# A node table of 16 numbers per row in place of 24, with the source's attention terms computed per chunk

**Trace summary.** How to read it: one execution, slowest core, us unless ns; L and a number is a source line. 1 busy time by engine, 2 the same in 40 slices (tenths; PEclk the granted TensorE clock), 3 DMA queues, 4 the chain that set the end, 5 groups by cost and what they waited for, 6 DMA issues and landing times. The chain is left out here.

```text
span 5422.5 us, 70779 instructions
## 1 busy us (share of the span) xinstructions
PE 2529.1 (47%) x28363; PEld 1881.4 (35%) x28363; DVE 2283.1 (42%) x4912; ACT 1251.7 (23%) x2843; POOL 2611.9 (48%) x2593
## 2 busy tenths in 40 slices
PE   5888988875999689993431211212212122100000
PEld 5788888874222467772220110101101011000000
DVE  8967666678444767871121110111101101111037
ACT  2444444432444445661010000000000000000000
POOL 0000000000645301327777777777777777777764
PEclk8989999985988788995555555555555555555555
DMA  1033333231877250002121111111111111111124
GB/s 33 6 41 41 41 41 41 41 41 26 174 163 175 60 8 10 11 12 57 32 38 21 31 31 19 31 21 31 31 19 31 24 27 31 19 29 21 16 52 121
DMA packets 317239, 230.07 MB, mean 42 GB/s; under 512 B 177821, under 2 KB 264654, under 8 KB 314638
## 3 DMA queue, kind: packets, MB, share of 16 engines
q1 hardware_dynamic: 213326, 179.40, 16.2%
q0 software_dynamic: 82016, 33.49, 6.5%
q10 hardware_dynamic: 21632, 13.63, 1.0%
HBM read 153.62 MB, written 72.71 MB: 42 GB/s over the span
## 5 line engine op out<-in xcount | busy, mean ns | idle before, releaser
L402 PE MATMUL bank<-arena 64*64 64x64 f32 (+13 forms) x26246 | 2274.3, 286 | 2094.1 <-DVE arena L1322 1017.0
L402 PEld LDWEIGHTS bank<-arena 64*64 64x64 f32 (+5 forms) x26246 | 1649.7, 163 | 2722.0 <-DVE arena L1322 1040.6
L390 POOL DMA_INDIRECT arena<-node_table,arena x2048 | 2060.9, 1006 | 624.1 <-issue 624.1
L1333 DVE COPY arena<-arena 128x4 f32<-128x4 f32 x32 | 6.4, 199 | 2228.4 <-DMA arena<-node_table,arena 2228.4
L896 ACT ACTIVATE arena<-arena 128x512 f32<-128x512 f32 x32 | 20.1, 629 | 2459.4 <-DVE arena L1341 2459.4
L367 POOL MEMSET arena<- 128x512 f32 x1 | 0.5, 529 | 1204.4 <-DVE h_res L1067 1204.4
L382 POOL DMA_INDIRECT edge_dst_terms<-arena,start_idx x128 | 126.0, 985 | 524.8 <-DVE h_res L1307 376.5
L402 PE MATMUL bank<-ident,arena 128*128 128x128 f32 (+2 forms) x2048 | 260.1, 290 | 76.6 <-DVE arena L1215 37.9
L402 PEld LDWEIGHTS bank<-ident,arena 128*128 128x128 f32 (+2 forms) x2048 | 226.1, 168 | 95.0 <-DVE arena L1215 38.0
L1204 DVE TENSOR_TENSOR arena<-arena 128x512 f32<-128x512 f32 x256 | 171.4, 691 | 179.9 <-DMA arena<-gate_rows 88.5
L371 POOL DMA_INDIRECT arena<-row_pivots,pivot_row_idx x128 | 133.8, 1045 | 218.4 <-DVE pivot_row_idx L1176 126.8
(11 more groups left out here) (357 smaller groups left out, 2651.3 us busy)
## 6 DMA issues: line engine op xcount, KB each, us to landing
arena<-gate_rows SPq DMA_DIRECT2D x256, 256.0 KB, 6.3
arena<-node_table,arena POOLq DMA_INDIRECT x2048, 2.4
sums_sorted<-arena SPq DMA_DIRECT2D x32, 768.0 KB, 3.4
expert_out<-arena SPq DMA_DIRECT2D x64, 256.0 KB, 4.0
arena<-expert_out SPq DMA_DIRECT2D x16, 1024.0 KB, 5.8
sort_exchange<-arena SPq DMA_DIRECT2D x14, 1024.0 KB, 4.3
arena<-in_x_dram ACTq DMA_DIRECT2D x36, 256.0 KB, 3.9
edge_dst_terms<-arena SPq DMA_DIRECT2D x1, 4096.0 KB, 13.4
```

Of the source, the lines that this page charges most:

```text
L390: G.indirect_dma_start(out=rch[:,j%NB,c,:],out_offset=None,in_=tbl, in_offset=bass.IndirectOffsetOnAxis(ap=gidx[:,j*CW+c:j*CW+c+1],axis=0) ...
L402: mm=lambda o,a,b,st=True,sp_=True: nc.tensor.matmul(o,a,b,start=st,stop=sp_,skip_group_check=True)
```

**Timings so far.**

| | us |
|---|---|
| median of 3 runs | 5413.38 |
| lowest, highest | 5411.36, 5430.06 |
| profiled execution's own time | 5424.25 |
| its span | 5422.5 |
| POOL busy | 2611.9 (48%) |
| DVE busy | 2283.1 (42%) |
| PE busy | 2529.1 (47%) |
| ACT busy | 1251.7 (23%) |
| edge gathers, first to last start | 2478.3 to 5162.0 |
| DVE busy in 3300 to 4000 | 117.83 of 700.00 |
| POOL busy in 3300 to 4000 | 538.18 of 700.00 |

**Task.**

```python
M = 16384                                    # nodes; 262144 edges
h = (x_flat @ W_gat).reshape(M, 4, 4)        # heads x experts: 16 numbers per node
a_src = (h * att_src).sum(-1)                # 4 numbers per node
a_dst = (h * att_dst).sum(-1)
e = leaky_relu(a_src[src] + a_dst[dst], 0.2) # src, dst: the edges and a loop per node
e_max = segment_max(e, dst)
ee = exp(e - e_max[dst])
alpha = ee / (segment_sum(ee, dst)[dst] + 1e-16)
agg = segment_sum(h[src] * alpha[:, :, None], dst) + b_gat
# layer norm, mean over heads, top 2 of 4 experts, softmax weights, experts' outputs added
```

**Modification.** The table's rows shrink from 24 numbers to 16 (h alone). The gathers write 16 of the 24 places of each edge in the chunk buffer. Per chunk VectorE multiplies the gathered 64x16 numbers by the source's attention weights into a new tile `hm` and sums them in fours into `ee`, then adds the destination's terms in place. The first edge's destination terms are computed from its row too. The node terms themselves are still computed as before, for the destination and for the nodes' own loops.

```diff
--- before.py
+++ after.py
@@ -68,7 +68,7 @@
         pt=lambda n,s,d=F32: ctx.enter_context(nc.psum_tensor(n,s,d))
         sem=lambda n: ctx.enter_context(nc.semaphore(n))
         dram=lambda n,s,d=F32: nc.dram_tensor(n,s,d,kind="Internal").ap()
-        xTd=dram("xT_d",(32*D,512)); tbl=dram("node_table",(M,ROW)); yd=dram("expert_out",(M,4*D))
+        xTd=dram("xT_d",(32*D,512)); tbl=dram("node_table",(M,16)); yd=dram("expert_out",(M,4*D))
         keys_d=dram("sorted_keys",(NE,)); sort_d=dram("sort_exchange",(NE,)); piv_d=dram("row_pivots",(P,RC//64)); first_d=dram("row_firsts",(P,))
         ep_d=dram("end_positions",(M+1,)); ad_e=dram("edge_dst_terms",(NE,4)); gates_d=dram("gate_rows",(4,8,8,512)); sums_d=dram("sums_sorted",(NE,ROW))
         H=sb("h_res",[P,NT,D]); ident=sb("ident",[P,P]); ones_f=sb("ones_f",[P,P])
@@ -103,7 +103,7 @@
         rowx=late([3,20]); crow=late([2,20]); fixr=late([ROW]); fixw=late([2,4]); dst0=late([ROW]); cT=late([5,P]); cM=late([P+1]); cS=late([P+1]); zfill=bump(11400,C0)([512])
         land2=bump(D0,TOTAL)([NT,32]); land3=land2.rearrange("p t w -> p (t w)").rearrange("p (t w) -> p t w",w=64); same=bump(D0,TOTAL)([RC])
         strm=bump(C0,D0); adx=strm([RC,4]); rch=strm([NB*CW,ROW]).rearrange("p (s c) f -> p s c f",s=NB)
-        ee=strm([CW,4]); mm_=strm([CW+1,4]); xe=strm([2*CW,4]).rearrange("p (k c) f -> p k c f",k=2); carry=strm([2,ROW])
+        ee=strm([CW,4]); mm_=strm([CW+1,4]); xe=strm([2*CW,4]).rearrange("p (k c) f -> p k c f",k=2); carry=strm([2,ROW]); hm=strm([CW,16])
         s_ld=sem("edges_loaded"); s_const=sem("constants_ready"); s_v=sem("dve_step"); s_key=sem("keys_ready")
         s_sd=sem("sort_block_ready"); s_st=sem("sort_block_stored"); s_sl=sem("sort_block_loaded")
         s_ks=sem("keys_stored"); s_fr=sem("row_firsts_loaded"); s_i2=sem("search_indices_ready"); s_l2=sem("pivots_gathered"); s_l3=sem("blocks_gathered")
@@ -297,7 +297,7 @@
                 if k%2:
                     j=k//2
                     sp.wait_ge(s_gtm,j+1)
-                    sp.dma_start(t4[:,8*j:8*j+8,:],nodeG[:,8*j:8*j+8,:]).then_inc(s_tst,16)
+                    sp.dma_start(t4[:,8*j:8*j+8,:],nodeG[:,8*j:8*j+8,0:16]).then_inc(s_tst,16)
             sp.wait_ge(s_xst,32*GI); sp.wait_ge(s_tst,16*GI)
 
             def y_load(i):
@@ -383,11 +383,11 @@
                     in_=nodeG[:,t,20:24],in_offset=None,bounds_check=NE-1,oob_is_err=False).then_inc(s_ads,16)
             for B in AL: need(pool,B,A_STEPS,AI-1,"dve:h","act:oTs","pe:pj")
             pool.wait_ge(s_tst,16*GI); pool.wait_ge(s_xst,32*GI); pool.wait_ge(s_gn,2*GI); pool.wait_ge(s_gx,2*GI)
-            G.indirect_dma_start(out=dst0,out_offset=None,in_=tbl,in_offset=bass.IndirectOffsetOnAxis(ap=didx[:,0:1],axis=0)).then_inc(s_d0,16)
+            G.indirect_dma_start(out=dst0[:,0:16],out_offset=None,in_=tbl,in_offset=bass.IndirectOffsetOnAxis(ap=didx[:,0:1],axis=0)).then_inc(s_d0,16)
             for j in range(NCH):
                 if j>=NB: pool.wait_ge(s_sst[j%NB],16*(j//NB))
                 for c in range(CW):
-                    G.indirect_dma_start(out=rch[:,j%NB,c,:],out_offset=None,in_=tbl,
+                    G.indirect_dma_start(out=rch[:,j%NB,c,0:16],out_offset=None,in_=tbl,
                         in_offset=bass.IndirectOffsetOnAxis(ap=gidx[:,j*CW+c:j*CW+c+1],axis=0)).then_inc(s_gat[j%NB],16)
             for k in range(NB): pool.wait_ge(s_sst[k],16*len(range(k,NCH,NB)))
             G.indirect_dma_start(out=fixr,out_offset=None,in_=sums_d,in_offset=bass.IndirectOffsetOnAxis(ap=fidx[:,0:1],axis=0)).then_inc(s_fg,16)
@@ -1325,13 +1325,16 @@
                 c0=j*CW; cs=slice(c0,c0+CW); b=j%2; R=rch[:,j%NB,:,:]
                 if j==0:
                     dve.wait_ge(s_adl,16); dve.wait_ge(s_d0,16)
-                    lk(V.tensor_copy(adx[:,0,:],dst0[:,20:24]))
+                    lk(V.tensor_tensor(dst0[:,0:16],dst0[:,0:16],gatt[:,1,:],ALU.mult))
+                    lk(V.tensor_reduce(adx[:,0,:],dst0[:,0:16].rearrange("p (g e) -> p g e",g=4),AX.X,ALU.add))
                 for f in range(4):
                     last=V.tensor_tensor_scan(adx[:,cs,f],cont[:,cs],adx[:,cs,f],0.0 if j==0 else adx[:,c0-1,f:f+1],ALU.mult,ALU.add)
                 lk(last)
                 dve.wait_ge(s_gat[j%NB],16*CW*(j//NB+1))
                 V.tensor_copy(mm_[:,0,:],carry[:,1-b,20:24])
-                lk(V.tensor_tensor(ee,R[:,:,16:20],adx[:,cs,:],ALU.add))
+                lk(V.tensor_tensor(hm,R[:,:,0:16],gatt[:,0,:].unsqueeze(1).broadcast_to((P,CW,16)),ALU.mult))
+                lk(V.tensor_reduce(ee,hm.rearrange("p c (g e) -> p c g e",g=4),AX.X,ALU.add))
+                lk(V.tensor_tensor(ee,ee,adx[:,cs,:],ALU.add))
                 lk(V.scalar_tensor_tensor(out=ee,in0=ee,scalar=0.2,in1=ee,op0=ALU.mult,op1=ALU.max))
                 for f in range(4):
                     last=V.tensor_tensor_scan(mm_[:,1:CW+1,f],neg[:,cs],ee[:,:,f],carry[:,1-b,20+f:21+f],ALU.add,ALU.max)
```

**Effect.** The edit hardly moved the run time (+0.45%).

| | before | after |
|---|---|---|
| median us (13 runs each, in the same comparison) | 5430.06 | 5451.18 |
| lowest to highest | 5411.36 to 5441.51 | 5442.74 to 5465.34 |
| profiled execution's own time | 5424.25 | 5433.25 |
| span | 5422.5 | 5431.5 |
| DVE busy | 2283.1 | 2359.6 |

The ratio is 1.0045, with a 95% interval of 1.0031 to 1.0058: about 24 us slower (the two medians are 21 us apart). The two profiled executions are 9.0 us apart, so this one pair of traces holds only a part of the difference.

What follows compares the result with a forecast made beforehand. GpSimd's issuing of row gathers was taken to set the pace in the changed stage. 5413.4 us before, plus 22 for held gathers and 2.5 for the last chunk, gave about 5438 us, 8 in 10 between 5412 and 5468.

Steps and rivals of the forecast that it cites:

- within 0.5%: Whole kernel: the time stays within 0.5% of that before; chance 0.48.
- slower: Whole kernel: the time grows by over 0.5%; chance 0.47.
- the starting point: Whole kernel: the time before the change, taken as 5413.4 us, to which the added terms were summed.
- The pace by the issue of gathers: Gather stage: GpSimd's issuing of row gathers sets the pace, 0.94 us each with 0.30 us before the next.
- nothing saved by shorter rows: Gather issue: cost goes by rows, not bytes, so 16 numbers in place of 24 save nothing there, little in landing.
- The rival: Gather issue: each gives back as little as 20 ns, 41 us over 2,048, ending near 5397 us; no separate chance given.
- The last chunk's tail: Last chunk: the new VectorE product and reduction lie on the path, +2.4 us, and +0.1 for the joints.
- The held gathers: Gather stage: new product and reduction hold up GpSimd's issue, 0.7 us per chunk for both, 22 us over 32 chunks.

**Why the prediction was right, and where its sum was not.**

The forecast was 5438 us, 25 us over the time of before, nearly even between "within 0.5%" and "slower". The kernel took 5451.18 us and became slower by 0.45% (0.31 to 0.58%), about 24 us, which is within 0.5% though its interval isn't. The time is 13 us over the forecast because of the starting point: three executions of the kernel before had a median of 5413.4 us, the thirteen of the comparison one of 5430.06. The size of the step agrees; the sum that led to it does not. The main cause of the measured outcome is one that the forecast didn't have: the smaller table moved the DRAM tensors behind it, and the loads of `gate_rows` in an earlier layer became slower, which cost about 12 to 17 of the 24 us. That the tensors lie in the order of their declarations is assumed; the runs fit it.

**The pace by the issue of gathers, and nothing saved by shorter rows: right.** A gather of 16 numbers per row costs GpSimd 1,006 ns on average, as one of 24 did, at least 940 ns in both, with 0.30 us between two. With the narrow table and no new VectorE work (the source's terms left out) the first gather to the last took 2681.0 us, against 2683.7 before. The rival, 20 ns or more back per gather, 41 us in all, is not there: those 2.7 us are 1.3 ns per gather, and with the wide table and no new work this stage took anything from 2677.4 to 2683.7 us.

**The last chunk's tail, +2.5 us: right.** It measured +2.44 us. Doing the product and the reduction twice per chunk added another 2.4 behind the last gather.

**The held gathers, 0.7 us in each of 32 chunks, 22 us: the step that failed.** The forecast was that the new product and the new reduction would each hold up GpSimd's issue of gathers. In the profiled execution of the change the stage of the gathers did not grow at all, 2683.4 us against 2683.7. It was wrong in two ways. First, the reduction never held one: in the six traces of kernels with the new work 186 gathers started inside a reduction, and none took more than 0.95 us. Second, whether the product holds one is not a matter of averages but of some hundredths of a microsecond. VectorE begins a chunk when the last gather has landed, and the product starts some 2.3 to 2.7 us behind that gather's start in nearly all chunks, which is not far from two periods of 1.25 us (a gather of 0.94 and 0.30 to the next); so in 30 or 31 of the 31 chunks of each trace the product starts within 0.2 us of the start of some gather. If it starts behind it, or less than 0.03 us ahead, the gather runs in 0.94 to 0.95 us. If it starts 0.04 to 0.2 us ahead, the gather takes 1.84 to 2.00 us and ends 0.8 us behind the product; between 0.03 and 0.04 both occur. The gather after that starts in the last 0.15 us of the product or behind it and isn't delayed (in three of the 186 chunks it started sooner, and took 1.11 to 1.19 us). In the profiled execution of the change one chunk of 31 fell on the costly side, in that of the change with `gate_rows` put back to its old place 15, and then the stage was 13.9 us longer. With one small copy put behind the product, so that the product starts sooner by the 0.07 to 0.08 us that the copy had been ahead, gathers were held in 18 of 31 chunks, the stage was 22.9 us longer and the kernel's ratio to before 1.0073 in place of 1.0045. So the product can cost about what was forecast, but in the change's trace it mostly doesn't.

On this the Trainium skill (SBUF — State Buffer, section "SBUF: two separate sides" with its part "Who interferes with whom") says that a VectorE instruction with two inputs in SBUF contends with a GpSimd instruction that reads SBUF, whichever starts first blocking the other, and that on trn2 a `tensor_reduce` does not contend. If a gather, whose offsets lie in SBUF, counts as one that reads SBUF, the forecast should by that rule have priced the product alone; the traces agree, 1.99 us for a gather that starts just behind the product's start and 0.94 us for one inside the reduction. They differ from it in whichever starts first: a product that started 0.03 us behind a gather wasn't blocked for the gather's 0.94 us, but ran its 1.22 us beside it, and a product that started up to 0.03 us ahead of a gather didn't block it, but itself took up to 1.29 us.

**What was not in the sum: the placement.** With the instructions, the table's width and its values as before and only the DRAM tensors behind it moved as the change moves them, the kernel took 1.0031 (1.0018 to 1.0045) of the time of before, 17 us. With `gate_rows` (and `sums_sorted`, declared behind it) put back where it lay and the others left moved, it took 1.0011 (1.0002 to 1.002). With the table moved and nothing else, 0.9997 (0.9985 to 1.0008). And the change with its old room kept took 1.0019 (1.0004 to 1.0033) in place of 1.0045. The place of `sums_sorted`, which is stored during the gathers and read behind them, isn't seen to cost anything: from the last gather's start to the end were 260.5 to 260.9 us in the five traces without the new work and 262.8 to 263.4 in the five with it once, wherever the tensors lay. Where these microseconds lie can be read in the stage of the gate loads, from 1345 to 1790 us. By the profile's windows (the stretch, its length, busy time of TensorE, its weight loads, VectorE, ScalarE and GpSimd with the numbers of instructions; then the granted clock, the DMA engines' busy share, GB/s), before:

```profile
1345.00:1790.00 445.00, 399.99 (x1332) 116.64 (x1332) 205.87 (x310) 172.94 (x282) 247.42 (x238) 0.90 0.75 165
```

with only the places changed:

```profile
1345.00:1790.00 445.00, 401.45 (x1332) 117.50 (x1332) 201.77 (x309) 172.73 (x282) 241.70 (x235) 0.90 0.81 164
```

and with `gate_rows` put back:

```profile
1345.00:1790.00 445.00, 395.46 (x1332) 117.13 (x1332) 215.47 (x313) 176.34 (x283) 251.01 (x239) 0.87 0.78 173
```

At the same clock of 0.90 the DMA engines are busy for 0.81 in place of 0.75 of the stretch to move the same 164 to 165 GB/s: the same bytes keep them busy longer. Over all eleven traces, the five with `gate_rows` in its new place have a share of 0.80 to 0.83 and spread the 256 loads over 430.8 to 438.0 us (mean 435.7); the six with it in its old place have 0.73 to 0.78 and 416.6 to 435.0 us (mean 424.6). The shares don't overlap; the spreads do, by one trace at the old place with 435.0 us (the new work with the wide table). The granted clock in the stretch was 0.86 to 0.90 in both groups, so it doesn't explain the difference. The first gather started at 2487.2 us on average with the new place and at 2477.8 with the old, some 9 us apart. VectorE's waits for these loads went from 75 us on average at the old place to 81 at the new, with a range of over 20 us in either group, so the way from the slower loads to the later first gather is seen in the starts and not wait by wait. Each of these loads spreads one row of 2 KB over all 128 partitions; the traces do not show why one place serves that more slowly than another, and this was not tried.

**The whole.** Placement is 12 to 17 us: the narrow table alone measured 1.0023 (1.001 to 1.0035), the moved tensors alone 1.0031, and keeping the old room took 0.0026 off the change. The rest is the tail, 2.4 us, and held gathers. The terms alone, with the wide table, measured 1.0017 (1.0003 to 1.0031), about 9 us, of which 2.4 are the tail. That leaves some 7 us for held gathers, as if they were held in about 7 chunks of 31; the traces show 1, 2, 3, 7 and 15 in the five kernels that have the product behind the small copy, and 2 in that one. How many the untraced executions of the change had can't be seen, executions of one kernel differ by 20 us and more, and the ratios' intervals are 5 to 9 us to either side, so the split of the 24 us between placement and held gathers is known no better than that. That placement and terms are each there is what the runs show. The total agrees with the forecast's 25 us by chance of sizes: a held-gather term of 22 us that was about three times too large, and a placement term of 12 to 17 us that was missing.

**What to carry to other kernels.**

A change of a DRAM tensor's size can move the tensors declared behind it, and a stage that has nothing to do with the change can pay for it. Compare the stages ahead of the change in the two traces first; and before crediting a difference under 0.5% to the arithmetic, time the old kernel with the new layout, and the new one with the old tensor's room kept. Where VectorE's work is started by the landing of a GpSimd DMA and long two-input operations stand first, their place against GpSimd's period can be worth more than their length: a small operation moved by 0.08 us was worth 0.28% here. Work put into VectorE's idle time beside a stage that waits for GpSimd is nearly free where it doesn't hold up a gather, except in the last chunk, where it is on the path.

**What the runs showed of the hardware.**

- Two kernels with the same instructions and another order and other sizes of DRAM tensors differed by 0.31% (0.18 to 0.45%). Loads that spread one row of `gate_rows` over 128 partitions landed in 7.0 to 7.4 us (median) at the new place and 5.7 to 6.3 at the old one; one kernel with the new place had 6.3 us, but a DMA share of 0.81 like the others there.
- The issue of an indirect gather of 128 rows costs the same for rows of 64 and of 96 bytes: 940 ns at least, 1,006 on average.
- A gather whose start falls 0.04 to 0.2 us behind the start of a VectorE product over 128x1024 takes 1.84 to 2.00 us and ends 0.8 us behind the product. One whose start falls ahead of the product's, or less than 0.03 us behind it, takes 0.94 to 0.95, and the product then takes 1.21 to 1.29 us. One that starts inside a reduction over the same numbers takes 0.94 to 0.95 (186 gathers in six traces).
- The landing of a chunk's last gather sets the phase of the next VectorE work against GpSimd's period of 1.25 us so regularly that what the 64 gathers of a chunk take beyond 0.94 us each is, in nearly all chunks, near one of three values: 3.9, 4.2 or 5.3 us.
